# A 16-pair attention stage: the gate's VectorE work spread over five rounds, a table load issued earlier, and the first score tile of a round placed behind the front product

## The chip, the cores and the metric

The kernel runs on one core of a Trainium2 chip. The metric is the device time of one execution in microseconds (us). Each profile is one execution recorded by the hardware profiler; its times count from the span's start.

## The reference

The input is 32 images of 256 channels by 14 x 14. Three blocks follow one another (all f32):

```python
# 1. spectral filter along channels, 1x1 convolution
f = rfft(x over channels) * wfilt;  d = irfft(f)
x = x + gelu(einsum(d, conv_w) + conv_b)
t = x as tokens                                   # (32, 196, 256)
# 2. attention, 16 heads of 16
q, k, v = layernorm(t) @ w_qkv + b_qkv;  q, k = layernorm per head * scale + bias
t = t + softmax(q k^T / 4) v @ w_proj + b_proj
# 3. mixture of experts, top 2 of 8, and a shared expert
xt = layernorm(t)
scores = softmax(xt @ gate_w.T);  w, idx = top_k(scores, 2)
t = t + sum_e w_e * (gelu(xt @ w1[e].T + b1[e]) @ w2[e].T + b2[e])
      + gelu(xt @ sw1.T + sb1) @ sw2.T + sb2
```

The result has the shape of the input.

## The kernel before

`attention` works on 16 pairs of images (392 tokens, four blocks of 98), and at the end `experts` runs the routed experts on sorted tokens. The change touches `attention` alone. There every engine runs the same skeleton, `schedule`: a prologue, 16 iterations, one for each pair (two a pass of a loop, the first and the last ones unrolled), and two drains. An iteration has 16 rounds r = 0 to 15, and in them lies the work of four pairs at once, each at another stage:

- `rounds`: attention of the present pair. PE computes one score product SC0 (line 1024), ACT its exponential (line 661), PE the product with V of the round before (line 1064).
- `tile`: a score product SC1 of the next pair (two a round in rounds 6 to 13), only for the largest score of a row: PE writes SC1 (line 1024), VectorE reduces it to MX (line 835), and the next tile waits for that reduction, as there is one SC1. After tile 15 `centre` turns MX.
- `front`, and `half` as its first part: the stages 0 to 8 of the pair after (transform, convolution, layer norm, Q, K, V). Front 1 (round 4) is the convolution and ends in a Gelu on ACT (line 609); front 3 (round 7) the variance, with XN on VectorE (line 810) behind two activations; half 4 lies in round 8, fronts 4, 5, 6 in rounds 9, 11, 13; front 6 ends in VectorE's copy VS (line 815).
- `burst` (round 4) and `results` (rounds 6 to 9, 11 to 13, 15): the shared expert of a pair two before; `burst` ends with eight Gelus on ACT and `close`, which loads the table of exponential and logarithm again. A `results` is 12 products (line 1133).
- `post`: the gate of the pair before. Round 4 takes statistics (lines 727, 733), ACT forms RSG in round 5. In round 6 VectorE makes the normed tokens XNT in four instructions (line 739), rounds them to f16 as XRH (line 745; the remainder is GpSimd's, line 512, in round 8 of its queue, which waits for nothing else), and then ranks the experts: LG, TOPG, A, Q, LE, A again twice (lines 747 to 763). Round 8 has the ranks, weights and counts (lines 766 to 781). Each instruction counts the semaphore `gstep` up by one, and the waits of the other engines are numbers of that count.

Within a round each engine takes its part in the order in which `schedule` calls it: rounds, turns, post, the first tile, half, front, burst, results, the other tiles. A group of instructions has to wait its turn in its engine's queue, whatever it depends on.

Of the kernel before, what the change touches and what calls it, by code (L numbers as in the profile page):

```python
# [109 lines left out]
def attention(nc, keep, entry_d, ws_d, rows_t, x, filt, cst, conv_wT, conv_b, wqkT, bqk, qk_sb, wv, bv, wp, bp,  # L110
# [3 lines left out]
    with ctx:  # L114
# [129 lines left out]
        def schedule(eng, front, rounds, tile, centre, tail, post, shared_weights, turns, slices, results,  # L244
# [9 lines left out]
            def iteration(j, u, ahead=2):  # L254
                mid = (j, 1) if u == 0 else (j + 1, 0)
                c = 2 * j + u - 2
                fused = not (isinstance(j, int) and 2 * j + u < 2)
                for r in range(STEPS):
                    rounds(r, j, u)
                    if fused and r in (0, 2):  # L260
                        turns(r // 2, c)
                    if not (isinstance(j, int) and 2 * j + u == 0):
                        post(r, c + 1, ahead == 2)
                    tiles = TILES_AT[r] if ahead >= 1 else ()
                    for s in tiles[:1]:
                        tile(s, *mid)
                    if ahead == 2 and r in HALF_AT:
                        half(HALF_AT[r], j + 1, u)
                    if ahead == 2 and r in STAGE_AT:
                        front(STAGE_AT.index(r), j + 1, u)  # L270
                    if r == BURST:
                        burst(c, fused, mid if ahead >= 1 else None)
                        close()
                    if fused and r in RESULT_AT:
                        results(RESULT_AT[r], c)
                    for s in tiles[1:]:
                        tile(s, *mid)
# [172 lines left out]
        def _(pool):  # L450
# [58 lines left out]
            def post(r, b, ahead):  # L509
                if r == 8:  # L510
                    pool.wait_ge(gstep, GSTEPS * b + 13)
                    nc.gpsimd.tensor_tensor(XRH[:, :, C:2 * C], XNT[:], XRH[:, :, 0:C], ALU.subtract).then_inc(pstep, 1)
                if r == 12:
                    pool.wait_ge(counts_out, b + 1)
                    pool.wait_ge(gstep, GSTEPS * b + 27)
                    pool.wait_ge(pstep, PSTEPS * b + 1)
# [40 lines left out]
        def _(act):  # L557
# [10 lines left out]
            def post(r, b, ahead):  # L568
                if r == 2:
                    act.wait_ge(turned, b + 1)  # L570
                    if not (isinstance(b, int) and b == 0):
                        act.wait_ge(gstep, GSTEPS * b - GSTEPS + 12)
                        act.wait_ge(trb_done, b)
# [7 lines left out]
                if r == 7:  # L581
                    act.wait_ge(gstep, GSTEPS * b + 18)
                    nc.scalar.activation(LE[:], LE[:], ACT.Exp).then_inc(astep, 1)
# [5 lines left out]
            def take_logits(b):  # L589
                act.wait_ge(logits, b + 1)  # L590
                if not (isinstance(b, int) and b == 0):
                    act.wait_ge(gstep, GSTEPS * b - GSTEPS + 14)
                nc.scalar.copy(ZL[:], LP).then_inc(logits_out, 1)
# [7 lines left out]
            def front(s, j, u):  # L601
                a = 2 * j + u
                if s == 1:
                    act.wait_ge(conv_done, a + 1)
                    if not (isinstance(a, int) and a < 3):
# [87 lines left out]
        def _(dve):  # L693
# [27 lines left out]
            def post(r, b, ahead):  # L721
                at = lambda k: GSTEPS * b + k
                tt, ts, red = nc.vector.tensor_tensor, nc.vector.tensor_scalar, nc.vector.tensor_reduce
                if r == 4:
# [7 lines left out]
                    for i in range(COMBOS):  # L732
                        nc.vector.bn_aggr(MV[:, i, :], ST[:, i, :]).then_inc(gstep, 1)
                if r == 6:
                    dve.wait_ge(astep, 3 * b + 2)
                    if not (isinstance(b, int) and b == 0):
                        dve.wait_ge(pstep, PSTEPS * b)
                    for i in range(COMBOS):
                        ts(XNT[:, i, :], TR[:, i, :], MV[:, i, 0:1], RSG[:, i:i + 1], ALU.subtract,
                           ALU.mult).then_inc(gstep, 1)  # L740
                    dve.wait_ge(gstep, at(12))
                    if not (isinstance(b, int) and b == 0):
                        dve.wait_ge(x_out, 16 * b)
                        dve.wait_ge(xs_turned, 2 * b)
                    nc.vector.tensor_copy(XRH[:, :, 0:C], XNT[:]).then_inc(gstep, 1)
                    dve.wait_ge(logits_out, b + 1)
                    tt(LG[:], ZL[:].rearrange("p (i e) -> p i e", e=NE), RSG[:].rearrange("p (i o) -> p i o", o=1)
                       .to_broadcast([TT, COMBOS, NE]), ALU.mult).then_inc(gstep, 1)
                    dve.wait_ge(gstep, at(14))
                    red(TOPG[:], LG[:], AX.X, ALU.max).then_inc(gstep, 1)  # L750
# [3 lines left out]
                    tt(Q[:], other, mine, ALU.is_gt).then_inc(gstep, 1)  # L754
                    dve.wait_ge(gstep, at(15))
                    tt(LE[:], LG[:], TOPG[:].rearrange("p (i o) -> p i o", o=1).to_broadcast([TT, COMBOS, NE]),
                       ALU.subtract).then_inc(gstep, 1)
                    dve.wait_ge(gstep, at(17))
                    flat = A[:].rearrange("p i e j -> p i (e j)")
                    tt(flat, flat, keep.TAB[0:TT, T_LOW:T_LOW + NE * NE].rearrange("p (o m) -> p o m", o=1)  # L760
                       .to_broadcast([TT, COMBOS, NE * NE]), ALU.mult).then_inc(gstep, 1)
                    dve.wait_ge(gstep, at(19))
                    tt(A[:], A[:], Q[:], ALU.add).then_inc(gstep, 1)
                if r == 8:
                    dve.wait_ge(gstep, at(20))
                    red(RK[:].rearrange("p (i e) -> p i e", e=NE), A[:], AX.X, ALU.add).then_inc(gstep, 1)
                    dve.wait_ge(astep, 3 * b + 3)
                    red(SUM[:], LE[:], AX.X, ALU.add).then_inc(gstep, 1)
                    dve.wait_ge(gstep, at(21))
                    ts(R16[:, 0:COMBOS * NE], RK[:], 2.0, None, ALU.is_lt).then_inc(gstep, 1)  # L770
                    dve.wait_ge(gstep, at(22))
# [3 lines left out]
                    dve.wait_ge(gstep, at(24))  # L775
                    tt(SV[:, 1, :].rearrange("p (i e) -> p i e", e=NE), LE[:], RCP[:].rearrange("p (i o) -> p i o", o=1)
# [3 lines left out]
                    token = ENTRY[:, :, :, 2:3].rearrange("p c i o -> p c (i o)")  # L780
                    ts(token, token, float(NT), None, ALU.add).then_inc(gstep, 1)
                if r == 13:
                    dve.wait_ge(pstep, PSTEPS * b + 4)
# [116 lines left out]
        def _(pe):  # L900
# [85 lines left out]
            def post(r, b, ahead):  # L986
# [19 lines left out]
                if r == 10:  # L1006
                    if ahead:
                        pe.wait_ge(qk_evac, 8 * b + 28)
                    else:
                        pe.wait_ge(logits_out, b + 1)  # L1010
                        pe.wait_ge(hg_done, FT * b)
                    pe.wait_ge(gstep, GSTEPS * b + 23)
                    n = COMBOS * NE
# [532 lines left out]
```

## Time and profile before

| | us |
|---|---|
| median of 3 runs | 2197.28 |
| lowest and highest | 2189.58, 2199.57 |
| the profiled execution | 2194.75 |
| its span | 2192.6 |
| mean granted clock of TensorE (1 is 2.4 GHz) | 0.917 |
| PE busy in the span | 1812.4 (83%) |
| VectorE (DVE) busy | 1242.0 (57%) |
| ScalarE (ACT) busy | 916.6 (42%) |
| GpSimd (POOL) busy | 859.3 (39%) |

The profile's strip of 40 slices shows two parts: up to about 1540 us the attention with PE at 7 to 8 tenths and a clock that changes between 0.8 and 1.0, and from there the experts with PE at 9 and the clock at 1.0. The page's chain of what ended last reaches back only through the experts, so the attention part is read from the waits and the timelines of one iteration.

### The profile page before, as it was taken

How to read it: one execution, taken by the hardware profiler on the slowest of the kernel's cores; microseconds unless marked ns; L12 is line 12 of the kernel's file. 1: busy time of each engine (PE TensorE's matmuls, PEld its weight loads, DVE VectorE, ACT ScalarE, POOL GpSimd, SP SyncE). 2: the span in 40 equal slices, each digit the busy share in tenths (PEclk: the TensorE clock that was granted, in tenths of full speed). 3: DMA queues.
4: the chain of work that ended last, by engine and by line, in shares of the span. 5: the costliest groups of instructions: out<-in, count | busy, mean ns of one | idle time of the engine just before them, and what ended most of it. 6: DMA issues, size and time to landing. Idle time of an engine off the chain costs nothing. (4 is left out here: it accounts for less than half of the span.)

```text
span 2192.6 us, 44497 instructions
## 1 busy us (share of the span) xinstructions
PE 1812.4 (83%) x14280; PEld 1248.1 (57%) x14280; DVE 1242.0 (57%) x2867; ACT 916.6 (42%) x1526; POOL 859.3 (39%) x955
## 2 busy tenths in 40 slices
PE   4547688787787887888878878788599999999997
PEld 2223345454454553544545545456489999999996
DVE  1245556656555565564755655643366666666665
ACT  1215444444444444444444445453244444444443
POOL 1210131532523415224144153235266555555554
PEclk8769889999998998999999999889799999999999
DMA  3322331331322413223134133210932232222222
GB/s 108 74 38 67 82 90 36 84 81 55 75 60 62 98 40 73 70 68 80 45 75 100 36 66 74 62 45 19 348 55 50 46 50 46 50 48 49 47 50 38
DMA packets 125995, 150.11 MB, mean 68 GB/s; under 512 B 18958, under 2 KB 105026, under 8 KB 125504
## 3 DMA queue, kind: packets, MB, share of 16 engines
q1 hardware_dynamic: 100096, 118.72, 20.9%
q0 software_dynamic: 25792, 29.87, 8.3%
q8 instruction: 79, 1.29, 0.3%
q14 instruction: 28, 0.23, 0.0%
HBM read 90.79 MB, written 58.19 MB: 68 GB/s over the span
## 5 line engine op out<-in xcount | busy, mean ns | idle before, releaser
L661 ACT ACTIVATE PR<-SC 98x784 f32<-98x784 f32 x256 | 211.4, 826 | 459.7 <-PE SC L1024 458.8
L1241 ACT ACTIVATE H<-hp,B1E 128x256 f32<-128x256 f32 x448 | 212.4, 474 | 335.1 <-PE hp L1418 335.0
L835 DVE TENSOR_REDUCE MX<-SC 98x4 f32<-98x784 f32 x256 | 249.2, 974 | 109.3 <-PE SC L1024 108.9
L1418 PE MATMUL hp<-XT,W1H 128*128 128x256 f16 x1792 | 298.2, 274 | 1.3 <-ACT XT L1235 1.3
L1418 PE MATMUL hp<-XT,W1L 128*128 128x256 f16 x896 | 245.0, 273 | 0.0
L1428 PE MATMUL yp<-W2L,HH 128*128 x896 | 244.2, 273 | 0.0
L1428 PE MATMUL yp<-W2H,HH 128*128 x896 | 244.2, 273 | 0.0
L1428 PE MATMUL yp<-W2H,HL 128*128 x896 | 244.2, 273 | 0.0
L1024 PE MATMUL SC<-KS,QS 48*98 48x196 f16 x1024 | 103.9, 285 | 150.0 <-DVE MX L835 146.6
L1303 DVE TENSOR_TENSOR HL<-H,HH 128x256 f16<-128x256 f32 x448 | 191.4, 427 | 15.5
L1376 POOL DMA_INDIRECT out<-Y,DEST x112 | 182.6, 1630 | 30.8 <-issue 16.7
L1418 PEld LDWEIGHTS hp<-XT,W1H 128*128 x1792 | 175.8, 98 | 22.4 <-issue 1.6
L1024 PEld LDWEIGHTS SC<-KS,QS 48*98 48x98 f16 x1024 | 46.1, 129 | 234.5 <-DVE MX L835 203.8
L499 POOL TENSOR_TENSOR LO<-QC,HI 128x784 f16<-128x784 f32 x32 | 58.3, 1822 | 296.3 <-DVE HI L827 296.3
L1120 PE MATMUL F<-XC,S1H 128*128 128x392 f16 x512 | 136.1, 350 | 30.4 <-ACT RQ L609 28.3
L1064 PE MATMUL AV<-PR,V 98*32 98x196 f32 x2048 | 146.8, 360 | 9.0 <-ACT PR L661 9.0
L1133 PE MATMUL AV<-S2H,HHS 128*98 128x256 f16 x512 | 148.6, 290 | 4.3 <-POOL HLS L549 2.9
L517 POOL TENSOR_TENSOR SV<-PFX,CNT 98x32 f32<-98x32 f32 x16 | 4.5, 280 | 366.6 <-ACT PFX L599 366.6
L1133 PE MATMUL AV<-S2L,HHS 128*98 128x256 f16 x512 | 146.4, 286 | 0.0
L1133 PE MATMUL AV<-S2H,HLS 128*98 128x256 f16 x512 | 145.8, 285 | 0.0
L1308 DVE SCALAR_TENSOR_TENSOR Y<-yp,B2E 128x256 f32<-128x256 f32 x112 | 42.4, 420 | 173.5 <-PE yp L1428 173.5
L535 POOL DMA_INDIRECT entry_d<-ENTRY,SLOT x128 | 124.3, 971 | 40.0 <-issue 40.0
(181 smaller groups left out, 3787.4 us busy)
## 6 DMA issues: line engine op xcount, KB each, us to landing
WC<-in_w SPq DMA_DIRECT2D x64, 256.0 KB, 4.1
FL<-in_filt SPq DMA_DIRECT2D x16, 588.0 KB, 7.4
QS<-split_d SPq DMA_DIRECT2D x96, 98.0 KB
KS<-split_d SPq DMA_DIRECT2D x96, 98.0 KB
ws_d<-WCH_H SPq DMA_DIRECT2D x64, 128.0 KB, 1.8
ws_d<-WCH_L SPq DMA_DIRECT2D x64, 128.0 KB, 1.9
X<-in_x SPq DMA_DIRECT2D x16, 392.0 KB, 6.5
split_d<-HI SPq DMA_DIRECT2D x16, 392.0 KB, 3.2
```

The source lines that it names most:

```text
L535: nc.gpsimd.indirect_dma_start(entry_d, bass.IndirectOffsetOnAxis(ap=SLOT[:, k:k + 1], axis=0), ENTRY[:, c, i, 1:3], None).then_inc(sent, 16)
L661: nc.scalar.activation(PR[s % 3].rearrange("p h i n -> p h (i n)"), SC[0][0:TT, :, 0:NT], ACT.Exp, scale=HD ** -0.5).then_inc(ex_done, 1)
L835: nc.vector.tensor_reduce(MX[:, 0:2, 2 * pp:2 * pp + 2, combo], SC[1][0:TT, :, 0:NT].rearrange("p h (i n) -> p h i n", i=2), AX.X, ALU.max ...
L1024: mm = nc.tensor.matmul(slot[0:TT, hh, i * HW:(i + 1) * HW], lhs[r, pair0 + i, at:at + TT], rhs[r, pair0 + i, width:width + HW], start=Tru ...
L1064: mm = nc.tensor.matmul(AV[32 * h:32 * h + 32, 0, quad % 2 * HW:(quad % 2 + 1) * HW], V[u][:, 2 * img + kt, 4 * quad + h, :], PR[p % 3][:, ...
L1120: mm = nc.tensor.matmul(F[:, f % 2, 0:NT], w[:, at], XT[:, x, :], start=(k == 0 and w is S1H and x == k), stop=(k == CT - 1 and w is S1L))
L1133: mm = nc.tensor.matmul(AV[0:TT, 1, t % 2 * C:(t % 2 + 1) * C], h[:, f, t * TT:(t + 1) * TT], w[:, f * C:(f + 1) * C], start=(f == 0 and h ...
L1241: nc.scalar.activation(H[f % 4][:], hp[f % 4][:, 0:SLOTS], ACT.Gelu, bias=bias[:, f:f + 1], scale=1.0 / WSCALE).then_inc(gelu_done, 1)
L1303: nc.vector.tensor_tensor(HL[:, f, :], H[f % 4][:], HH[:, f, :], ALU.subtract).then_inc(hl_done, 1)
L1376: nc.gpsimd.indirect_dma_start(out, bass.IndirectOffsetOnAxis(ap=DEST[:, u, s:s + 1], axis=0), Y[u][:, s, :], None, compute_op=ALU.add).th ...
L1418: mm = nc.tensor.matmul(hp[f % 4][:, 0:SLOTS], w[:, at], XT[:, x, :], start=(k == 0 and w is w1h and x == k), stop=(k == CT - 1 and w is w1l))
L1428: mm = nc.tensor.matmul(yp[s][:, 0:C], h[:, f, s * P:(s + 1) * P], w[:, at], start=(f == 0 and h is HH and w is w2h), stop=(f == FT - 1 an ...
```

## The change

The gate's work of round 6 is dealt out. Round 6 keeps LG, TOPG, A, Q and LE; round 7 gets the two further steps on A and the first two XNT; round 9 the other two XNT; round 10 the rounding to XRH. GpSimd's remainder moves to round 11 of its queue. The counts in the waits follow the new order. The load of the Gelu table is written out ahead of ACT's wait for the convolution. In the rounds with a `results`, the first tile comes behind half, front and burst on every engine. No instruction of arithmetic is added or removed.

```diff
                     tiles = TILES_AT[r] if ahead >= 1 else ()
-                    for s in tiles[:1]:
-                        tile(s, *mid)
+                    if not r in RESULT_AT:
+                        for s in tiles[:1]:
+                            tile(s, *mid)
                     if ahead == 2 and r in HALF_AT:
...
                     if r == BURST:
                         burst(c, fused, mid if ahead >= 1 else None)
                         close()
+                    if r in RESULT_AT:
+                        for s in tiles[:1]:
+                            tile(s, *mid)
                     if fused and r in RESULT_AT:
                         results(RESULT_AT[r], c)
...
             def post(r, b, ahead):                       # GpSimd
-                if r == 8:
-                    pool.wait_ge(gstep, GSTEPS * b + 13)
+                if r == 11:
+                    pool.wait_ge(gstep, GSTEPS * b + 28)
                     nc.gpsimd.tensor_tensor(XRH[:, :, C:2 * C], XNT[:], XRH[:, :, 0:C], ALU.subtract).then_inc(pstep, 1)
...
             def front(s, j, u):                          # ScalarE
                 a = 2 * j + u
                 if s == 1:
+                    nc.scalar.preload_act_table_set("gelu_and_others")
                     act.wait_ge(conv_done, a + 1)
...
+                def normed(first):                       # VectorE, in post
+                    for i in (first, first + 1):
+                        ts(XNT[:, i, :], TR[:, i, :], MV[:, i, 0:1], RSG[:, i:i + 1], ALU.subtract,
+                           ALU.mult).then_inc(gstep, 1)
                 if r == 6:
                     dve.wait_ge(astep, 3 * b + 2)
-                    if not (isinstance(b, int) and b == 0):
-                        dve.wait_ge(pstep, PSTEPS * b)
-                    for i in range(COMBOS):
-                        ts(XNT[:, i, :], TR[:, i, :], MV[:, i, 0:1], RSG[:, i:i + 1], ALU.subtract,
-                           ALU.mult).then_inc(gstep, 1)
-                    dve.wait_ge(gstep, at(12))
-                    if not (isinstance(b, int) and b == 0):
-                        dve.wait_ge(x_out, 16 * b)
-                        dve.wait_ge(xs_turned, 2 * b)
-                    nc.vector.tensor_copy(XRH[:, :, 0:C], XNT[:]).then_inc(gstep, 1)
                     dve.wait_ge(logits_out, b + 1)
...
                     tt(LE[:], LG[:], TOPG[:].rearrange("p (i o) -> p i o", o=1).to_broadcast([TT, COMBOS, NE]),
                        ALU.subtract).then_inc(gstep, 1)
-                    dve.wait_ge(gstep, at(17))
+                if r == 7:
+                    dve.wait_ge(gstep, at(13))
                     flat = A[:].rearrange("p i e j -> p i (e j)")
...
                     tt(A[:], A[:], Q[:], ALU.add).then_inc(gstep, 1)
+                    if not (isinstance(b, int) and b == 0):
+                        dve.wait_ge(pstep, PSTEPS * b)
+                    normed(0)
...
+                if r == 9:
+                    normed(2)
+                if r == 10:
+                    dve.wait_ge(gstep, at(27))
+                    if not (isinstance(b, int) and b == 0):
+                        dve.wait_ge(x_out, 16 * b)
+                        dve.wait_ge(xs_turned, 2 * b)
+                    nc.vector.tensor_copy(XRH[:, :, 0:C], XNT[:]).then_inc(gstep, 1)
```

## Rows read from the trace of the kernel before

**Rows 1.** Waits of PE from 240 to 1400 us: who for whom, total, times, longest.

```profile
PE SC L1024 <- DVE MX L835: 118.9, 83, 7.1
PE F L1120 <- ACT RQ L609: 28.3, 12, 2.6
```

**Rows 2.** PE's timeline, tile 2 of two other iterations: start, duration, instruction, idle before.

```profile
343.22 0.56 PE L1024 MATMUL SC<-KS,QS 48*98 48x196 f16 x4 [6.07 <-DVE MX L835]
...
1305.91 0.56 PE L1024 MATMUL SC<-KS,QS 48*98 48x196 f16 x4 [6.02 <-DVE MX L835]
```

**Rows 3.** PE's timeline, rounds 4 to 10 of one iteration.

```profile
759.93 0.51 PE L1120 MATMUL F<-XC,S1H 128*128 128x392 f16 x2 [2.42 <-ACT RQ L609]
...
771.65 0.37 PE L1024 MATMUL SC<-KS,QS 48*98 48x196 f16 x4
...
779.72 0.56 PE L1024 MATMUL SC<-KS,QS 48*98 48x196 f16 x4 [6.26 <-DVE MX L835]
...
786.81 0.37 PE L1024 MATMUL SC<-QS,KS 49*98 49x196 f16 x4
...
791.05 0.33 PE L1024 MATMUL SC<-QS,KS 49*98 49x196 f16 x4
...
792.29 0.37 PE L1024 MATMUL SC<-KS,QS 48*98 48x196 f16 x4 [0.43 <-DVE MX L835]
...
794.01 0.27 PE L1133 MATMUL AV<-S2H,HHS 128*98 128x256 f16 x1
...
795.62 0.33 PE L1024 MATMUL SC<-QS,KS 49*98 49x196 f16 x4
```

**Rows 4.** VectorE's timeline, rounds 6 and 7 of that iteration, and the copy of round 13.

```profile
771.77 2.55 DVE L739 TENSOR_SCALAR XNT<-TR,MV,RSG 98x256 f32<-98x256 f32 x4
774.36 0.69 DVE L745 CAST XR<-XNT 98x1024 f16<-98x1024 f32 x1
774.97 0.18 DVE L747 TENSOR_TENSOR LG<-ZL,RSG 98x32 f32<-98x32 f32 x1
...
775.29 2.24 DVE L753 TENSOR_TENSOR A<-LG 98x256 f32<-98x256 f32 x1
777.45 0.41 DVE L754 TENSOR_TENSOR Q<-LG 98x256 f32<-98x256 f32 x1
...
777.90 0.42 DVE L760 TENSOR_TENSOR A<-A,TAB 98x256 f32<-98x256 f32 x1
...
778.70 0.97 DVE L835 TENSOR_REDUCE MX<-SC 98x4 f32<-98x784 f32 x1
...
781.22 0.56 DVE L845 TENSOR_TENSOR ON<-OC,OS 128x392 f32<-128x392 f32 x1
...
782.30 0.97 DVE L835 TENSOR_REDUCE MX<-SC 98x4 f32<-98x784 f32 x1
...
812.23 1.22 DVE L815 COPY VS<-F 98x1024 f32<-98x1024 f32 x1 [0.92 <-PE F L928]
```

**Rows 5.** GpSimd's timeline beside them.

```profile
771.93 1.60 POOL L491 TENSOR_TENSOR G<-XC 128x784 f32<-128x784 f32 x1 [1.02 <-DVE XC L806]
775.13 2.12 POOL L512 TENSOR_TENSOR XR<-XNT,XR 98x1024 f16<-98x1024 f32 x1 [1.60 <-DVE XR L745]
```

**Rows 6.** Stretches: length, busy PE, PEld, DVE, ACT, POOL, granted clock, DMA share, GB/s.

```profile
759.90:762.50 2.60, 2.57 (x16) 1.54 (x17) 0.67 (x1) 1.33 (x3) 1.81 (x1) 1.00 0.90 349
779.70:786.10 6.40, 6.38 (x31) 3.82 (x32) 2.98 (x5) 2.06 (x4) 0.00 (x0) 0.50 0.24 79
1282.30:1284.50 2.20, 0.00 (x0) 0.00 (x0) 1.52 (x8) 2.17 (x4) 0.00 (x0) 1.00 1.18 158
1285.00:1288.00 3.00, 3.00 (x11) 1.32 (x9) 0.37 (x1) 0.59 (x1) 2.10 (x2) 0.50 0.56 156
```

**Rows 7.** ACT's timeline, round 4 of the same iteration.

```profile
755.57 0.82 ACT L661 ACTIVATE PR<-SC 98x784 f32<-98x784 f32 x1 [2.64 <-PE SC L1024]
...
757.99 1.28 ACT L609 ACT_TABLE_LOAD   x1
```

More of the change, by code:

```diff
@@ L514, in post @@
                     pool.wait_ge(counts_out, b + 1)
-                    pool.wait_ge(gstep, GSTEPS * b + 27)
+                    pool.wait_ge(gstep, GSTEPS * b + 25)
                     pool.wait_ge(pstep, PSTEPS * b + 1)
@@ L571, in post @@
                     if not (isinstance(b, int) and b == 0):
-                        act.wait_ge(gstep, GSTEPS * b - GSTEPS + 12)
+                        act.wait_ge(gstep, GSTEPS * b - GSTEPS + 27)
                         act.wait_ge(trb_done, b)
@@ L581, in post @@
                 if r == 7:
-                    act.wait_ge(gstep, GSTEPS * b + 18)
+                    act.wait_ge(gstep, GSTEPS * b + 13)
                     nc.scalar.activation(LE[:], LE[:], ACT.Exp).then_inc(astep, 1)
@@ L591, in take_logits @@
                 if not (isinstance(b, int) and b == 0):
-                    act.wait_ge(gstep, GSTEPS * b - GSTEPS + 14)
+                    act.wait_ge(gstep, GSTEPS * b - GSTEPS + 9)
                 nc.scalar.copy(ZL[:], LP).then_inc(logits_out, 1)
@@ L748, in post @@
                        .to_broadcast([TT, COMBOS, NE]), ALU.mult).then_inc(gstep, 1)
-                    dve.wait_ge(gstep, at(14))
+                    dve.wait_ge(gstep, at(9))
                     red(TOPG[:], LG[:], AX.X, ALU.max).then_inc(gstep, 1)
@@ L754, in post @@
                     tt(Q[:], other, mine, ALU.is_gt).then_inc(gstep, 1)
-                    dve.wait_ge(gstep, at(15))
+                    dve.wait_ge(gstep, at(10))
                     tt(LE[:], LG[:], TOPG[:].rearrange("p (i o) -> p i o", o=1).to_broadcast([TT, COMBOS, NE]),
                        ALU.subtract).then_inc(gstep, 1)
-                    dve.wait_ge(gstep, at(17))
+                if r == 7:
+                    dve.wait_ge(gstep, at(13))
                     flat = A[:].rearrange("p i e j -> p i (e j)")
@@ L761, in post @@
                        .to_broadcast([TT, COMBOS, NE * NE]), ALU.mult).then_inc(gstep, 1)
-                    dve.wait_ge(gstep, at(19))
+                    dve.wait_ge(gstep, at(14))
                     tt(A[:], A[:], Q[:], ALU.add).then_inc(gstep, 1)
+                    if not (isinstance(b, int) and b == 0):
+                        dve.wait_ge(pstep, PSTEPS * b)
+                    normed(0)
                 if r == 8:
-                    dve.wait_ge(gstep, at(20))
+                    dve.wait_ge(gstep, at(15))
                     red(RK[:].rearrange("p (i e) -> p i e", e=NE), A[:], AX.X, ALU.add).then_inc(gstep, 1)
@@ L768, in post @@
                     red(SUM[:], LE[:], AX.X, ALU.add).then_inc(gstep, 1)
-                    dve.wait_ge(gstep, at(21))
+                    dve.wait_ge(gstep, at(18))
                     ts(R16[:, 0:COMBOS * NE], RK[:], 2.0, None, ALU.is_lt).then_inc(gstep, 1)
-                    dve.wait_ge(gstep, at(22))
+                    dve.wait_ge(gstep, at(19))
                     nc.vector.reciprocal(RCP[:], SUM[:]).then_inc(gstep, 1)
@@ L774, in post @@
                         ts(MK[:, c, :], RK[:], float(c), None, ALU.is_equal).then_inc(gstep, 1)
-                    dve.wait_ge(gstep, at(24))
+                    dve.wait_ge(gstep, at(21))
                     tt(SV[:, 1, :].rearrange("p (i e) -> p i e", e=NE), LE[:], RCP[:].rearrange("p (i o) -> p i o", o=1)
@@ L1011, in post @@
                         pe.wait_ge(hg_done, FT * b)
-                    pe.wait_ge(gstep, GSTEPS * b + 23)
+                    pe.wait_ge(gstep, GSTEPS * b + 20)
                     n = COMBOS * NE
```

## Prediction

> **What bounds the kernel now.** The page's strip shows PE nearly full in the experts and at 7 to 8 tenths, under a clock that moves, in the attention part; the change lies in the attention part alone, and the chain of what ended last doesn't reach back to it. So I read next for whom PE waits there. One pair leads: PE's score tiles wait for VectorE's reductions, 118.9 us in 83 waits, the longest 7.1; second is the wait of the shared expert's first product for the Gelu, 28.3 us in 12 [rows 1]. The timeline of PE then shows that the first sum is not spread evenly. Twelve iterations have one wait of 6.0 to 6.5 us, always at tile 2 in round 6 (the first and the last of them in [rows 2]), and some five or six of 0.4 to 0.5 us each, such as tile 6's [rows 3]. VectorE's timeline says why: tile 1 is on PE at 771.65, but between 771.77 and 778.70 VectorE works on the gate, and only then reduces it [rows 3, 4]. GpSimd makes it longer: A takes 2.24 us and the equally large Q 0.41, and A lies beside GpSimd's remainder (775.13 to 777.25); the four XNT likewise lie beside GpSimd's square (771.93 to 773.53) [rows 4, 5].
>
> The idle time has a second price. From 779.7 to 786.1 the granted clock is 0.50, which is 1.2 of 2.4 GHz, with PE busy 6.38 of 6.40 us [rows 6]; at the full clock the same work would be some 3.2 us. So one gate costs PE about 6.3 + 3.2 us, and PE bounds nearly everything else in an iteration.
>
> **Round 6.** VectorE starts with LG where XNT stood, at 771.77. A starts 0.32 later (775.29 less 774.97), at 772.09, and is then beside the square, which ends at 773.53. In the trace A ended 0.28 behind the GpSimd instruction beside it (777.53 against 777.25), so here at 773.81. Q starts 0.08 before A's end, Q and LE take 0.45 (777.45 to 777.90), and the reduction starts at 774.18. Tile 2 followed the start of that reduction by 1.02 (778.70 to 779.72), so it comes at 775.20: **4.52 us earlier** [rows 3 to 5]. If A is not held, its start-to-start is some 0.33 as Q's and tile 2 comes 1.4 us earlier still; if it were held longer than the square, nothing here shows by what. I take the held case, the nearer row. PE's idle before tile 2 shrinks from 6.26 to 1.74.
>
> The Trainium skill (SBUF — State Buffer, "Who interferes with whom") says that a VectorE instruction with two SBUF inputs and a GpSimd one that reads SBUF exclude each other for the whole instruction, by order of issue. The trace shows this for A beside the remainder, not yet beside the square; by the rule the time is the held case, without it the rival below.
>
> **Rounds 7 and 8.** From tile 2 to the start of round 9 took 11.33 us (779.72 to 791.05), 7.09 up to round 8 and 4.24 in it [rows 3]. A full round at the full clock is 4.57 in round 9, with 0.43 idle at its first tile, about 0.5 with the overlap that a stop loses: 4.07. At the full clock the 7.09 becomes about 4.08. VectorE's queue in round 7 gets the two steps on A (0.80, from 777.90 to 778.70) behind ON and the weights' low half (1.08), and two XNT [rows 4]. The four took 2.55, of which the square covers up to 1.60; I take 0.33 each, between 0.24 and 0.64. With these 1.45 us, and with XN ahead of tile 3's reduction, round 8's second tile becomes late by an estimated 0.5 (between 0, since PE has its own 4 us of work, and the whole 1.45). Together 4.08 + 4.24 + 0.5 = 8.82: **2.51 earlier**.
>
> **Rounds 9 to 13.** With the first tile behind the front, the reduction of the tile before it (0.97) is covered by 1.4 us of products (tile 6 and the front take 1.72 in round 9, 792.29 to 794.01), and the second tile is covered by the results as before. That saves the 0.5 in rounds 9, 11 and 12: **1.5**. In round 10, whose order stays, the rounding to XRH (0.61 from start to start) comes ahead of tile 8's reduction; half of it finds cover in a wait that is there anyway: **+0.26** (0 to 0.61). In round 13 the copy VS (1.22) now stands ahead of tile 14's reduction, so tile 15 waits instead of tile 14: **+0.11** (-0.5 to +0.8) [rows 3, 4]. The two XNT of round 9 lie in VectorE's idle time before the next reduction: 0, at worst 0.66.
>
> The new waits: XRH waits for the store of the pair before and for its turns, both an iteration old; behind it stands only tile 8's reduction. GpSimd's remainder waits in round 11 for XRH; behind it in GpSimd's queue are the counts of round 12, on SP's queue the store of the rows, and neither is needed before the next iteration. It is 2.12 us beside reductions that read PSUM, and I cost it at nothing.
>
> **Round 4.** The exponential ends at 756.39, the table load starts at 757.99 and takes 1.28 [rows 7]; PE's first product of the shared expert waits 2.42 up to 759.93 [rows 3]. Moved ahead of the wait for the convolution, the load runs 756.4 to 757.7, which is before anything on ACT could use the convolution. **1.30 earlier** (0 if ACT must be empty for longer before it may load). Everything behind (the Gelus, GpSimd's sum, the burst) moves along.
>
> The Trainium skill (ScalarE: Activation LUTs, "What ACT_TABLE_LOAD costs") prices a switch at 1283 ns for the load and about 1380 ns for a drain. The load's 1.28 agrees; a drain isn't seen between the instructions here, but were it to stand before a load that follows an exponential directly, the load would end at 759.05, and the move would save next to nothing: a rival below.
>
> **The sum.** -4.52 - 2.51 - 1.50 + 0.26 + 0.11 - 1.30 = -9.46 us for one iteration, twelve times -113.5. The 7.1 us wait of [rows 1] is a thirteenth in an iteration without a shared expert, and the last iteration with tiles has a shorter one: I take -10 for both together (0 to -19). The remaining 1.74 us before tile 2 can still bring the clock down. In one iteration 2.2 idle us at 1282 were followed by 0.50; in the one of [rows 3] 2.42 were followed by 1.00 [rows 6]. One such stretch costs 1.5 us (3.00 busy us at half clock). Between none and all twelve is 0 to 18; I take 9. From the profiled execution's 2194.75: 2194.75 - 113.5 - 10 + 9 = **2080 us**. That execution lies 2.5 below the median of the runs, well inside their spread of 10.
>
> **Rivals.**
> - *The clock still falls in every iteration.* The idle before tile 2 stays, at 1.74, and the work behind it stays at half clock: 3.2 instead of 0.75 on average, so 2080 - 9 + 38 = 2109 us. For it: 2.2 idle us did it once; against: 2.42 didn't. 0.18.
> - *A is not held by the square.* 13 x 1.4 us and the 9 of the clock less: 2053 us. For it: LG is on VectorE before the square begins; against: A was held by the remainder. 0.10.
> - *The load isn't covered* (the drain above): 13 x 1.25 more, 2096 us. Against: the load here starts right behind the instruction before it. 0.07.
> - *Another wait comes up in a shorter iteration*, in the loads of the stacked Q and K for tile 0 or in a store that XRH waits for, and takes a third of the gain: 2118 us. Nothing in PE's waits points to one now. 0.05.
> - *Slower: VectorE becomes the bound of rounds 7 to 13, and the clock stays at half there.* The reordering puts XN (round 7) and VS (round 13) in front of the reductions, and what was two short waits becomes one long one a round. Seven rounds of 4.1 are 29 us of PE at the full clock and twice that at half; 12 x (29 - 9.5) = +234, about 2430 us. It decides where more than 9.5 of those 29 us of work run at half clock, some two rounds in seven. Against it: rounds with 0.43 idle run at the full clock now, and most of them get less idle. 0.05.
> - The forecast itself: 0.55.
>
> **Range and chances.** 2055 to 2112 takes in the forecast with its unknowns (+-18 for the clock, -9 for the edges), the standing half clock, and the uncovered load; outside remain half of the unheld case, the other wait and the slower case, somewhat under 2 in 10. This kernel can tell about 0.5% (11 us) from no change. All cases but the last are faster by more: faster 0.93, within 0.5% 0.02, slower 0.05.
>
> **What would show it.** Right: PE's longest wait at tile 2 about 1.7 us, with A about 1.7 long beside the square; VectorE's five gate instructions some 2.4 us from LG to the reduction; the granted clock at 1.00 in rounds 7 and 8; no idle at tiles 6, 10 and 12, a short one at tiles 5 and 15; the table load under the convolution, and the wait of the shared expert's first product at 1.1 us. The iterations, on average 87.5 us apart now (343.22 to 1305.91 in eleven steps, [rows 2]), come some 78 apart. Wrong: a wait of 3 us or more at any tile, the clock at 0.50 behind it, or a second table load.

## The result and the profile after

The changed kernel took 2070.77 us (median of four runs, 2063.68 to 2078.16) beside 2197.33: a ratio of 0.943, 95% interval 0.9384 to 0.9477. Run again beside the last experiments it took 2069.15 beside 2194.77, 0.9413 (0.9382 to 0.9444). The forecast was 2080, so the gain is some 125 us where 117 were forecast.

The profiled execution took 2063.68 us, 131 less than the profiled one of before. PE's busy time falls by 37 us, with part of its time at half clock; the larger part of what went is idle time. Engines: busy us, share of the span, instructions.

```profile
PE 1775.5 (86%) x14280; PEld 1219.3 (59%) x14280; DVE 1210.5 (59%) x2867; ACT 915.6 (44%) x1526; POOL 860.7 (42%) x955
```

PE's waits from 240 to 1400 us, to be read beside [rows 1]. (In the changed kernel MX is L847, and the score products are L1036.)

```profile
PE SC L1036 <- DVE MX L847: 51.0, 71, 3.2
PE F L1132 <- ACT RQ L614: 11.5, 12, 1.0
```

The waits for the reductions lost 68 us and the wait for the Gelu 17. The 3.2 lies in the first iteration with a gate, where 7.1 lay. PE's timeline of one iteration, beside [rows 3]:

```profile
704.14 0.51 PE L1132 MATMUL F<-XC,S1H 128*128 128x392 f16 x2 [0.93 <-ACT RQ L614]
...
715.86 0.37 PE L1036 MATMUL SC<-KS,QS 48*98 48x196 f16 x4
719.30 0.37 PE L1036 MATMUL SC<-KS,QS 48*98 48x196 f16 x4 [1.63 <-DVE MX L847]
...
735.03 0.37 PE L1036 MATMUL SC<-KS,QS 48*98 48x196 f16 x4 [0.51 <-DVE MX L847]
...
751.45 0.37 PE L1036 MATMUL SC<-KS,QS 48*98 48x196 f16 x4 [0.46 <-DVE MX L847]
```

Tile 2 waits 1.63 us and not 6.26; tiles 6, 10 and 12 have no wait, tile 8 (round 10) 0.51 and tile 15 (round 13) 0.46. VectorE's timeline says why round 6 is short, beside [rows 4]:

```profile
715.99 0.18 DVE L747 TENSOR_TENSOR LG<-ZL,RSG 98x32 f32<-98x32 f32 x1
716.20 0.19 DVE L750 TENSOR_REDUCE TOPG<-LG 98x4 f32<-98x32 f32 x1
716.31 1.62 DVE L753 TENSOR_TENSOR A<-LG 98x256 f32<-98x256 f32 x1
717.85 0.41 DVE L754 TENSOR_TENSOR Q<-LG 98x256 f32<-98x256 f32 x1
718.18 0.18 DVE L756 TENSOR_TENSOR LE<-LG,TOPG 98x32 f32<-98x32 f32 x1
718.28 0.96 DVE L847 TENSOR_REDUCE MX<-SC 98x4 f32<-98x784 f32 x1
```

From LG to the reduction are 2.29 us where XNT to the reduction were 6.93. A is 1.62 long and ends 0.29 behind GpSimd's square, which is beside it now as the remainder was in [rows 5]:

```profile
716.15 1.49 POOL L495 TENSOR_TENSOR G<-XC 128x784 f32<-128x784 f32 x1 [1.02 <-DVE XC L818]
```

ACT loads the Gelu table right behind the exponential and under the convolution, 1.6 us earlier against the exponential's end than in [rows 7]:

```profile
701.28 0.82 ACT L666 ACTIVATE PR<-SC 98x784 f32<-98x784 f32 x1 [2.64 <-PE SC L1036]
702.12 1.28 ACT L608 ACT_TABLE_LOAD   x1
703.41 0.18 ACT L597 COPY ZL<-F 98x32 f32<-98x32 f32 x1
```

Last the clock, beside [rows 6]: busy time of the engines in a stretch, then the granted clock, DMA share, GB/s.

```profile
704.20:708.60 4.40, 4.40 (x27) 2.56 (x28) 2.20 (x8) 2.39 (x5) 3.39 (x3) 1.00 0.94 327
...
719.30:721.00 1.70, 1.70 (x18) 0.98 (x19) 1.29 (x2) 0.94 (x2) 0.00 (x0) 1.00 0.00 0
721.30:724.20 2.90, 2.90 (x13) 1.58 (x12) 2.46 (x6) 1.12 (x2) 0.00 (x0) 0.50 0.32 103
```

In this iteration the clock still fell behind tile 2's wait of 1.63, from 721.1 on. It did so in 4 of the 12 iterations of this profile, and in 1 of 12 in the profile of the second run; before, in 12 of 12.

A round is best measured from one SC0 product of PE to the next. Means over the twelve iterations that have a shared expert, in us, beside the forecast's steps:

| rounds | before | after | difference | forecast |
|---|---|---|---|---|
| 3, 4 | 18.30 | 16.06 | -2.24 | -1.30 |
| 6 to 8 | 20.07 | 13.31 | -6.76 | -4.52 - 2.51 + 0.75 (clock) |
| 9, 11, 12 | 14.09 | 13.02 | -1.07 | -1.50 |
| 10 | 3.55 | 3.82 | +0.27 | +0.26 |
| 13 | 4.95 | 5.11 | +0.16 | +0.11 |
| the others | 26.68 | 26.57 | -0.11 | 0 |
| an iteration | 87.64 | 77.89 | -9.75 | -8.71 |

Twelve times 9.75 are 117 us; the 14 that are left of the 131 lie outside the twelve (forecast: 10), 3 of them ahead, 8 in the last two iterations, 3 behind.

### The profile page after: what moved, and what is told of

Its sections match the earlier page's. It is cut to its first block and busy times, and to the rows that moved or that the text cites. A ratio compares the mean times of both kernels' runs of the same rounds, so it can differ in the third digit from the quotient of the medians.

```text
span 2061.8 us, 44502 instructions
## 1 busy us (share of the span) xinstructions
PE 1775.5 (86%) x14280; PEld 1219.3 (59%) x14280; DVE 1210.5 (59%) x2867; ACT 915.6 (44%) x1526; POOL 860.7 (42%) x955
## 5 line engine op out<-in xcount | busy, mean ns | idle before, releaser
L847 DVE TENSOR_REDUCE MX<-SC 98x4 f32<-98x784 f32 x256 | 249.0, 973 | 100.1 <-PE SC L1036 99.7
L1036 PE MATMUL SC<-KS,QS 48*98 48x196 f16 x1024 | 99.5, 275 | 83.9 <-DVE MX L847 80.9
L1076 PE MATMUL AV<-PR,V 98*32 98x196 f32 x2048 | 141.1, 348 | 8.7 <-ACT PR L666 8.7
L1036 PEld LDWEIGHTS SC<-KS,QS 48*98 48x98 f16 x1024 | 44.3, 124 | 175.7 <-DVE MX L847 110.2
L516 POOL TENSOR_TENSOR XR<-XNT,XR 98x1024 f16<-98x1024 f32 x16 | 34.0, 2128 | 267.8 <-DVE XR L793 267.8
L1132 PE MATMUL F<-XC,S1H 128*128 128x392 f16 x512 | 130.9, 338 | 14.0 <-ACT RQ L614 11.5
L1145 PE MATMUL AV<-S2L,HHS 128*98 128x256 f16 x512 | 142.1, 277 | 0.0
```

What stands on the lines that cost most here:

```text
L847: nc.vector.tensor_reduce(MX[:, 0:2, 2 * pp:2 * pp + 2, combo], SC[1][0:TT, :, 0:NT].rearrange("p h (i n) -> p h i n", i=2), AX.X, ALU.max ...
L1036: mm = nc.tensor.matmul(slot[0:TT, hh, i * HW:(i + 1) * HW], lhs[r, pair0 + i, at:at + TT], rhs[r, pair0 + i, width:width + HW], start=Tru ...
L1076: mm = nc.tensor.matmul(AV[32 * h:32 * h + 32, 0, quad % 2 * HW:(quad % 2 + 1) * HW], V[u][:, 2 * img + kt, 4 * quad + h, :], PR[p % 3][:, ...
L1132: mm = nc.tensor.matmul(F[:, f % 2, 0:NT], w[:, at], XT[:, x, :], start=(k == 0 and w is S1H and x == k), stop=(k == CT - 1 and w is S1L))
L1145: mm = nc.tensor.matmul(AV[0:TT, 1, t % 2 * C:(t % 2 + 1) * C], h[:, f, t * TT:(t + 1) * TT], w[:, f * C:(f + 1) * C], start=(f == 0 and h ...
```

## The experiments

**The three parts, alone and together.** `e1_deal_only` is the changed kernel without these two edits, and `e4_deal_and_table` without the second alone; `e2_table_only` and `e3_order_only` are the kernel before with one of them, `e9_order_and_table` with both.

```diff
+                    nc.scalar.preload_act_table_set("gelu_and_others")    # e2, e4, e9
                     act.wait_ge(conv_done, a + 1)
...
-                    for s in tiles[:1]:                                   # e3, e9
-                        tile(s, *mid)
+                    if not r in RESULT_AT:
+                        for s in tiles[:1]:
+                            tile(s, *mid)
...
+                    if r in RESULT_AT:
+                        for s in tiles[:1]:
+                            tile(s, *mid)
                     if fused and r in RESULT_AT:
                         results(RESULT_AT[r], c)
```

> The changed kernel with its table load back behind the wait for the convolution and its score tiles back in front of the front product: of the three parts, only VectorE's gate work is dealt over rounds 6 to 10. Theory (the forecast's terms): the dealing alone shortens rounds 6 and 7, from 15.93 us together to some 8.4, and brings round 10's +0.3; the table load costs its 1.49 us in round 4 again and rounds 9, 11 and 12 stay at 4.57, 4.95, 4.95. Gain (7.5 - 0.3 - 0.3) x 12.5 = 86 us and some 10 for the edges and the clock: 2105, between 2095 and 2115. Rival 1 (the order of tiles carries rounds 6 and 7 as well, since without it tile 2 stands in front of the front product): rounds 6 and 7 shrink by less than 5 us, the time is above 2130. Rival 2 (the three parts overlap, each hides what the others leave): within 10 us of the changed kernel, under 2081.

> The kernel before with the table load ahead of the wait for the convolution, nothing else changed. Theory (forecast: the load hides under the convolution, its whole length is saved once an iteration): round 4 goes from 12.83 us to 11.3, the first shared-expert product waits 1.0 us instead of 2.6, and the time falls by 1.3 to 1.5 x 13.5 = 18 to 20 us, to 2178. Rival 1 (the load is queued behind ScalarE's exponential and a wait for its end, so that it ends no earlier): 2197. Rival 2 (the time saved in round 4 is given back in round 6, since VectorE's gate chain starts from the normalisation's statistics and those come no earlier): round 6 grows by what round 4 loses, 2195.

> The kernel before with the first score tile of a round behind the front product, nothing else changed. Theory (forecast): rounds 9, 11 and 12 lose 0.4 us each, round 13 gains 0.1 to 0.2, rounds 6 and 7 are held by VectorE and by the clock as before; -1.0 x 12 to 13 = -12 to -13, so 2185. Rival 1 (the order matters where the products wait, in rounds 6 and 7): these two fall by over 2 us, under 2165. Rival 2 (rounds 9, 11 and 12 shrink only where gate work has left VectorE's queue ahead of them): no change, 2195 to 2200.

> The changed kernel with its score tiles back in front of the front product (gate work dealt, table loaded early). Theory (forecast's terms): rounds 9, 11 and 12 are 0.4 us longer each than in the changed kernel, round 13 is 0.15 shorter, so +1.0 x 12.5 = +12 us: 2083, between 2078 and 2090. Rival 1 (the order gives nothing once VectorE's work is dealt): 2071. Rival 2 (without the order, tile 2 or tile 3 waits for a reduction that VectorE now takes up behind the gate work of rounds 7 and 8): rounds 6 to 8 longer by 1 us or more, above 2095.

> The kernel before with both the early table load and the first score tile behind the front product, VectorE's gate work left in round 6. The order alone had measured 2199.6 beside 2189.8, though its rounds 9, 11 and 12 were 0.38 shorter each, as forecast, and round 13 0.16 longer; in its profile round 4 was 14.4 us in 8 of 12 iterations, where before had 12.8 in most. Theory now: the order's -1.0 us an iteration is real and is eaten by a clock that falls in the 2.6 us in which the first shared-expert product waits for the table; with the table early that wait is 1.0, the clock holds, and the order's gain shows: 2162 - 12 = 2150 (2145 to 2155). Rival 1 (the order costs something besides the clock): 2160 to 2172. Rival 2 (round 4 has its long form from the order itself): round 4 above 13 in most iterations, 2165 or above.

| kernel | us | before beside it | ratio (95%) |
|---|---|---|---|
| dealing alone | 2101.07 | 2189.79 | 0.9591 (0.9557 to 0.9624) |
| table alone | 2162.23 | 2189.79 | 0.9865 (0.9834 to 0.9896) |
| order alone | 2199.58 | 2189.79 | 1.0040 (1.0018 to 1.0062) |
| dealing and table | 2078.95 | 2189.79 | 0.9476 (0.9446 to 0.9505) |
| order and table | 2159.46 | 2191.32 | 0.9867 (0.9835 to 0.9898) |

One of the six executions of dealing and table took 3011.5 us and is not in its ratio; the other five took 2072 to 2080.

The *dealing* is 89 us of the gain by itself, as its theory said: rounds 6 and 7 are 4.34 on average and, at full clock, 4.36 without the order (7.20 in its worst iteration), round 10 is 3.82.

The *table* gave 28 us where 18 to 20 were expected. The wait itself is worth what was forecast, 17.0 us in twelve:

```profile
PE F L1121 <- ACT RQ L610: 11.3, 12, 1.0
```

The rest lies where the clock falls less. In the twelve iterations of the two profiles round 7 went from 6.66 to 6.18 us on average, some 6 us, with less of it at half clock; rounds 0 and 1 from 3.61 and 2.54 to 3.24 and 2.39, another 6; and round 4 gave some 3 more than the wait, since it lost its falls (below) but half clock from round 3 still reaches into it in some iterations. Why less of round 7 is at half clock with the early load, I can't say.

The *order* alone made the kernel 0.4% slower, against its theory, although the rounds that the theory named did what it said: in the twelve iterations rounds 9, 11 and 12 took 4.20, 4.20 and 4.58 in place of 4.57, 4.57 and 4.95, and round 13 5.11 in place of 4.95. PE's short waits are gone; of 83 there remain 47:

```profile
PE SC L1028 <- DVE MX L839: 105.5, 47, 7.1
```

Those rounds gave 11 us in the twelve iterations, and two things took them back. First, the clock in round 4. The first product of the shared expert waits 2.42 us as before, but here the products behind it run at half:

```profile
764.93 0.83 PE L1124 MATMUL F<-XC,S1H 128*128 128x392 f16 x2 [2.42 <-ACT RQ L613]
```

```profile
764.00:764.90 0.90, 0.00 (x0) 0.00 (x0) 0.19 (x3) 0.89 (x3) 0.00 (x0) 0.99 1.03 345
765.00:768.20 3.20, 3.20 (x11) 1.44 (x12) 0.36 (x1) 0.94 (x2) 1.84 (x1) 0.50 0.75 290
```

That makes round 4 1.7 us longer (14.35 against 12.67), in 8 of 12 iterations where before had it in 3; rounds 3 and 4 together are 5 us longer in twelve iterations. Over all profiles with the late load (before and five experiments) the clock fell behind this wait of 2.3 to 2.6 us in 30 of 72 iterations; over the eight profiles with the early load, where the wait is about 1.0, in 0 of 96. That the early load ends these falls is so shown. That the order brings them is not: each count is of one execution, and `e5_clock_kept`, which has the old order, had 8 of 12 too. By the ratios the early load is worth some 30 us alone, 38 beside the order and 25 beside the dealing.

Second, the first two iterations, which have no `results`. There the first tile stands behind the front with nothing behind it to cover its reduction, so that the second tile of a round waits 1.07 us, and in round 13, behind the copy VS, 1.90. In the kernel before, the waits of rounds 9 to 13 there are 0.43 at most. The clock falls behind the last one (PE's next products L987 take 2.91 us, and 1.58 at full clock). Round 13 takes 5.10 in place of 3.64 and round 14 3.97 in place of 2.78.

```profile
291.61 0.37 PE L1028 MATMUL SC<-KS,QS 48*98 48x196 f16 x4 [1.07 <-DVE MX L839]
...
296.71 0.37 PE L1028 MATMUL SC<-KS,QS 48*98 48x196 f16 x4 [1.90 <-DVE MX L839]
...
297.98 2.91 PE L987 MATMUL F<-QSQ,K 128*128 128x392 f32 x4
```

Rounds 5 to 14 of these two together are 99.1 us with the order alone and 87.5 before, 94.5 with order and table against 83.2 with the table alone, 85.8 and 92.3 in the two profiles of the changed kernel against 79.3 without the order. That is why order and table, against its theory, measured like the table alone (Rival 1), although the clock behind the wait in round 4 held: the -0.95 an iteration in rounds 9 to 13 is real, some -11 us, but round 8 takes 2 of it back (4.40 in place of 4.22), and the first two iterations 11. Beside the other two parts the order is worth 10 us by the medians (2069.15 against 2078.95) and 14 by the ratios, about the 12 that were expected. This is a small difference: the intervals of these two ratios only just stand apart (up to 0.9444, and from 0.9446), and that of the first measurement (up to 0.9477) reaches over. Part of it may be the clock in round 7, which fell in 5 of 12 iterations without the order.

**The price of the idle time.** `e5_clock_kept` and `e11_clock_kept_longer` leave VectorE's 7 us where they were and give PE something to do meanwhile.

```diff
+                if k == 0 and not (isinstance(c, int) and c > PAIRS - 4):
+                    for _ in range(20):                                   # 26 in the longer one
+                        nc.tensor.matmul(F[:, 1, NT:512], K[:, IDENT, :], K[:, MEAN, 0:512 - NT], start=True, stop=True)
```

> The kernel before with 20 added products of 128 x 120 in round 6, between TensorE's first output product and tile 2, where it stood idle for 6.26 us; nobody reads their result. Nothing else is changed, VectorE's gate work is where it was. Theory (forecast: in rounds 7 and 8 the cost was the half clock that the idle stretch left behind): round 6 stays at 9.2 us, round 7 falls from 6.7 to about 4.1 with its products at full clock, the time falls by 2.6 x 12 = 31 us and up to 36, to 2155. Rival (round 7 was bound by VectorE's queue, the slow products lay beside it): round 7 stays above 6 us, 2185 to 2195. Rival 2 (the added products lengthen the stretch, since the clock falls after it all the same): above 2195.

> The kernel before with 26 added products that nobody reads in place of 20, so that TensorE's idle time ahead of tile 2 goes from 1.6 to 2.0 us (with 20) to 0.2 to 0.6. With 20 the clock fell in round 7 in 8 of 12 iterations (6.04 us; 4.36 in the other 4), and in round 4 in 9 of 12. Theory (a fall in round 7 needs an idle stretch of over 1 us ahead of it; with 0.96 us in the short-gap kernel there was none in 12): round 7 is 4.36 in all 12, -1.68 x 8 = -13 beside the 2168 of 20 products: 2155. Rival (the clock falls after a stretch of dense work whatever the idle time, so what is kept in round 7 falls in round 4 or 3): rounds 3, 4 or 7 still have the long form in most iterations, 2165 to 2175.

With 20 products: 2168.19 beside 2191.32, 0.9878 (0.9854 to 0.9903), less than expected. An idle stretch of 1.6 to 2.0 us was left, and the clock still fell after it in 8 of 12 iterations (round 7 6.04 or 7.02; 4.36 in the others):

```profile
504.83 4.62 PE L1140 MATMUL F<-K 128*128 128x120 f32 x40
511.45 0.37 PE L1024 MATMUL SC<-KS,QS 48*98 48x196 f16 x4 [2.00 <-DVE MX L835]
```

With 26 the stretch is 0.4 to 0.7, and round 7 is 4.36 in all twelve: 2155.12 beside 2194.77, 0.9812 (0.9784 to 0.9840), the time that its theory gave.

```profile
755.22 5.96 PE L1140 MATMUL F<-K 128*128 128x120 f32 x52
761.65 0.37 PE L1024 MATMUL SC<-KS,QS 48*98 48x196 f16 x4 [0.47 <-DVE MX L835]
```

```profile
761.90:766.20 4.30, 3.87 (x36) 2.42 (x30) 2.94 (x5) 2.06 (x4) 0.00 (x0) 1.00 0.11 34
```

Round 7 gives 28 of the 40 us (6.66 to 4.36, twelve times); most of the others lie in rounds 0 and 1 (2.57 and 2.28 in place of 3.61 and 2.54), where the clock fell less, too. VectorE's queue in round 7 is what it was, so those 28 us were not VectorE's time on the path but the half clock that PE's idle time left behind. The changed kernel has most of them: its rounds 7 and 8 together are 8.97 in place of 10.88, 23 us in twelve iterations. The rival holds in part: with the load still late, the clock fell behind round 4's wait in 8 and 5 of 12 iterations (the expectation's 9 was a miscount by one) where before had 3, and with 26 products rounds 3 and 4 took 11 us back.

**Who holds VectorE in round 6.** `e6_remainder_late` moves GpSimd's remainder down its queue, in the kernel before:

```diff
-                if r == 8:
+                if r == 11:
                     pool.wait_ge(gstep, GSTEPS * b + 13)
```

> The kernel before with GpSimd's remainder of the normalised tiles moved from its place at round 8 in GpSimd's queue to round 11; VectorE's work untouched. Theory (forecast: A took 2.24 us and not 0.41 because of the remainder beside it): if the remainder starts later, A takes 0.41, tile 2's reduction comes 1.8 us earlier, round 6 goes from 9.2 to 7.4, the clock still falls: -1.8 x 12.5 = -23, 2168. Rival 1 (A is slow by its own form): A stays at 2.2, round 6 at 9.2, 2191. Rival 2 (GpSimd's queue has nothing that waits between rounds 8 and 11, so the remainder starts when it did): no change, and A as before.

2191.41 beside 2194.77, 0.9991 (0.9970 to 1.0013): Rival 2. The remainder starts 0.16 us ahead of A as ever, and A takes its 2.24; a place in a queue that waits for nothing is no place in time.

```profile
783.23 2.24 DVE L753 TENSOR_TENSOR A<-LG 98x256 f32<-98x256 f32 x1
```

```profile
783.07 2.12 POOL L512 TENSOR_TENSOR XR<-XNT,XR 98x1024 f16<-98x1024 f32 x1 [1.60 <-DVE XR L745]
```

The next three start from the changed kernel and move VectorE's instructions instead (counts in the waits follow). `e7_short_gap`:

```diff
                     red(TOPG[:], LG[:], AX.X, ALU.max).then_inc(gstep, 1)
...
-                    tt(A[:], other, mine, ALU.is_equal).then_inc(gstep, 1)
-                    tt(Q[:], other, mine, ALU.is_gt).then_inc(gstep, 1)
...
                 if r == 7:
...
+                    tt(A[:], other, mine, ALU.is_equal).then_inc(gstep, 1)
+                    tt(Q[:], other, mine, ALU.is_gt).then_inc(gstep, 1)
...
-                    normed(0)
...
                 if r == 9:
...
+                    normed(0)
                     normed(2)
```

> The changed kernel with its comparison A, held for 1.62 us beside GpSimd's square, and Q moved from round 6 to 7, where GpSimd has no tensor work beside them, and all four normalised tiles XNT in round 9; 13 of 31 steps renumbered. Theory: round 6 loses the 1.4 to 1.6 us in which TensorE waits for tile 2's reduction, A takes 0.41 us in round 7 in place of half of XNT, round 9 becomes 0.2 to 0.4 longer, and the clock no longer falls in round 7 of every third iteration (4 x 1.6 us less); (1.45 - 0.3) x 12.5 + 5 = 19 us: 2052, between 2044 and 2060. Rival (VectorE's queue is the bound of rounds 7 to 9, what leaves round 6 comes back there): 2066 to 2075.

2055.93 beside 2191.32, 0.9391 (0.9363 to 0.9419), within the range expected, but with an interval that overlaps the changed kernel's (0.9382 to 0.9444), and round 6 lost 0.67 and not 1.5. A takes 0.42 in round 7; in its stead the small LE, 0.18 in the changed kernel, is held for the rest of the square:

```profile
703.24 1.26 DVE L752 TENSOR_TENSOR LE<-LG,TOPG 98x32 f32<-98x32 f32 x1
704.42 0.96 DVE L847 TENSOR_REDUCE MX<-SC 98x4 f32<-98x784 f32 x1
...
707.82 0.42 DVE L757 TENSOR_TENSOR A<-LG 98x256 f32<-98x256 f32 x1
```

```profile
702.96 1.49 POOL L495 TENSOR_TENSOR G<-XC 128x784 f32<-128x784 f32 x1 [1.02 <-DVE XC L818]
```

Tile 2's wait was 0.7 to 0.96 here, and the clock fell in round 7 in none of 12. Round 9 took the two further XNT for nothing (4.20).

`e8_spread_late` also clears rounds 8, 10 and 13: RCP, MK, SV and ENTRY leave round 8, XRH round 10, all for round 11.

```diff
-                if r == 10:
-                    dve.wait_ge(gstep, at(27))
+                if r == 11:
+                    dve.wait_ge(gstep, at(22))
...
                     nc.vector.tensor_copy(XRH[:, :, 0:C], XNT[:]).then_inc(gstep, 1)
+                    dve.wait_ge(gstep, at(17))
+                    nc.vector.reciprocal(RCP[:], SUM[:]).then_inc(gstep, 1)
...
-                    if r in RESULT_AT:
+                    if r != 13 and r in RESULT_AT:
                         for s in tiles[:1]:
                             tile(s, *mid)
```

> As the kernel with the short gap, and besides: the reciprocal, MK, SV, ENTRY and the copy into XRH in round 11, and round 13's score tile in front of the front product again. Theory: round 8 loses the four to six small instructions of 0.18 us (4.57 back to 4.2), round 13 its 0.16, round 10 its 0.3, round 11 has room for them: -0.9 x 12 beside the other kernel, 2040, between 2032 and 2050. Rival 1 (GpSimd's remainder and its three gate operations become late with what they wait for, and round 13's reduction of Z with them): round 13 or 14 longer by 1 us or more, 2060 or above. Rival 2 (rounds 8, 10 and 13 are bound elsewhere): as the kernel with the short gap.

2075.90 beside 2191.32, 0.9465 (0.9441 to 0.9488): slower than the one before it. Rounds 8, 10 and 13 fell to 4.23, 3.55 and 4.95 as its theory said, but round 11 rose from 4.20 to 5.75. The place was near Rival 1's, the cause another: SV now met the remainder that XRH had just released, and was held for 2.13 us in place of 0.19.

```profile
836.10 2.13 DVE L788 TENSOR_TENSOR SV<-LE,RCP 98x32 f32<-98x32 f32 x1
```

```profile
836.04 2.15 POOL L516 TENSOR_TENSOR XR<-XNT,XR 98x1024 f16<-98x1024 f32 x1 [19.50 <-DVE RCP L784]
```

The reduction behind SV came late by as much, and tile 11 waited for it. Behind this new wait the clock fell in 4 of 12 iterations, in which round 12 took 6.16 in place of 4.58.

```profile
839.25 0.37 PE L1036 MATMUL SC<-KS,QS 48*98 48x196 f16 x4 [1.49 <-DVE MX L847]
```

`e10_gap_closed` keeps every such instruction clear of both. It has A and Q in round 7 and the four XNT in round 9, as `e7_short_gap` has, and round 13's tile in front, as `e8_spread_late` has; besides, it puts LE in round 7 (its exponential in ACT's round 8), SUM, RCP, MK, SV and ENTRY in round 10, XRH alone in round 11.

> The changed kernel once more, on the chip of the next three kernels, so that they can be compared with it directly: 0.943 of before, 2066 beside 2191.

> The kernel with the short gap, in which LE took the place of A as the instruction held by GpSimd's square (1.26 us in round 6, and 0.18 when nothing holds it): LE goes to round 7 and its exponential to round 8, SUM, RCP, MK, SV and ENTRY to round 10, the copy into XRH to round 11, and round 13's score tile stands in front of the front product. Theory (one instruction of VectorE with two SBUF inputs waits for GpSimd's square, whichever comes first; without one, tile 2's reduction starts about 1.1 us earlier): round 6 falls from 3.74 to about 3.0, where the output products end, round 8 from 4.60 to 4.25, round 13 from 5.11 to 4.95; round 7 may gain 0.2 from LE; -1.0 x 12.5 = -13 beside the short gap: 2043 beside before's 2191, ratio 0.932. Rival 1 (the reduction is held by the square itself): round 6 stays at 3.7. Rival 2 (VectorE is bound over rounds 7 to 10, what leaves 6 and 8 comes back in 7 and 10): within 5 us of the short gap, 2051 to 2061.

2043.84 beside 2194.77, 0.9298 (0.9271 to 0.9324), and 25 us under the changed kernel on the same chip (2069.15): the best of all. Round 6 is 2.72 in every iteration, round 7 3.99, round 8 4.25, round 13 4.95. In VectorE's queue only a reduction stands beside the square now, and it takes its usual time:

```profile
709.33 0.18 DVE L750 TENSOR_REDUCE TOPG<-LG 98x4 f32<-98x32 f32 x1
709.44 0.98 DVE L848 TENSOR_REDUCE MX<-SC 98x4 f32<-98x784 f32 x1
...
713.11 0.18 DVE L753 TENSOR_TENSOR LE<-LG,TOPG 98x32 f32<-98x32 f32 x1
713.22 0.42 DVE L757 TENSOR_TENSOR A<-LG 98x256 f32<-98x256 f32 x1
```

```profile
709.27 1.49 POOL L495 TENSOR_TENSOR G<-XC 128x784 f32<-128x784 f32 x1 [1.03 <-DVE XC L819]
```

That excludes Rival 1: what the square holds is the VectorE instruction with two SBUF inputs beside it, not the reduction from PSUM. Two tensors as inputs aren't the whole condition: in the kernel before, one of the four XNT, which read one tensor and two numbers a partition, takes 1.58 us beside the square in 13 of 16 iterations, and the others 0.41 (the shortest, the median and the longest of 64, in ns, are in this line).

```profile
L739 DVE TENSOR_SCALAR XNT<-TR,MV,RSG x64: 399/406/1586, 248.1 to 1495.2; 98x256 f32<-98x256 f32 x64
```

And A, with 0.42 in these three kernels, isn't slow by its form.

## Why the prediction came out nearly right, step by step

- **Round 6** went as worked out: LG to the reduction 2.29 us (2.41 forecast), A held by the square, PE idle 1.63 (1.74). The Trainium skill's rule (SBUF — State Buffer, "Who interferes with whom"), that a VectorE instruction with two SBUF inputs and a GpSimd one that reads SBUF contend, was the held case; the traces agree, for A at 1.62 us and then for LE at 1.26 and SV at 2.13 once they stood there.
- **Rounds 7 and 8**: 3.99 and 4.57 where the clock held, 8.56 together; from tile 2 on, as the forecast counts, 8.74 against 8.82. That PE's half clock was the cost there, and not VectorE, is shown by the longer of the two clock experiments. Where the clock still falls, the two rounds are 5.57 and 4.23, so one fall costs 1.24 (1.5 forecast).
- **Rounds 9 to 13**: -0.38 three times (-0.5 forecast), +0.27 and +0.16 as forecast. What failed is the count of where this step applies: I summed it over twelve iterations and looked at no others. In the first two, without `results`, the same edit costs 7 to 13 us.
- **Round 4** was under-sized: -1.49 (in the iterations without a fall, 12.83 to 11.34) against -1.30, since the copy ZL found cover as well. What I left out is the clock behind the wait for the Gelu: I had priced falls behind the new wait in round 6 only. The shorter wait in round 4 ends falls that before had in 3 of 12 iterations. In the profiled pair rounds 3 and 4 gave 11 us more than their step: 2 from ZL, 5 from three falls of 1.7 in round 4, and some 3 from a long fall in round 3, of which the execution of before happened to have two and the one of after one; that last part is luck.
- **The load under the convolution**: the Trainium skill's drain (ScalarE: Activation LUTs, "What ACT_TABLE_LOAD costs") is not seen here: the load starts 0.02 us behind the exponential, takes 1.28, and the copy ZL starts 0.01 behind it.
- **The clock in round 7**: I took half of the twelve falls as the likeliest, 9 us. The profiles had 4 and 1, so 5 us and 1.
- **The sum** came closer than its terms. The profiled pair differs by 131 us where 115 were forecast: 11 more in rounds 3 and 4, 6 more in rounds 6 to 8, 4 more outside the twelve iterations, but 5 less in rounds 9, 11 and 12. And the 10 for the iterations outside came near in part by luck, since the order took some 7 us there in this execution (85.8 against 79.3) that I had put at nothing.
- **The rivals**: a clock that falls in every iteration, an A that isn't held, a load that isn't covered, another wait, and VectorE as the bound all failed on the rows above. One sign of being wrong came once, outside the twelve: in the first iteration with a gate tile 2 waits 3.17 us, and from 250.1 to 256.5 the granted clock is 0.50; before, it waited 7.1 there. Of the last rival a piece was there: the order does put VectorE's reductions on the path where no `results` cover them.

Left open: why less of round 7 is at half clock with the early load alone, and why the same wait of 2.4 us is followed by a fall in one iteration and not in another. The order limited to iterations that have `results` was not tried; by the rounds of the first two iterations I estimate some 10 us more.

## What to carry to other kernels

Count a long wait on PE twice, once as idle time and once as the slow products behind it, and look for both at every wait that an edit shortens or leaves. Before moving VectorE's work, see what GpSimd runs at that time: an instruction of 0.2 us with two SBUF inputs costs 2 us in the wrong place, and moving the long one away only hands the wait to the next. An order that is covered by the work behind it needs that work in every iteration, the first and last ones too.

## What the runs showed of the hardware

How often the granted clock fell followed the length of the idle stretch ahead of it, but not strictly. Behind tile 2's wait in round 6 it fell in 12 of 12 iterations at 6.0 to 6.5 us (five kernels), in 8 of 12 at 1.6 to 2.0, in 5, 4, 3 and 1 of 12 at 1.4 to 1.7 (four profiles), and in none at under 1 us (four kernels). Behind round 4's wait of 2.3 to 2.6 us it fell in 2 to 8 of 12, in kernels that are the same in that round, and behind one of 0.9 to 1.0 in none of 96.

A short wait alone is no safeguard: in `e10_gap_closed` the clock fell in round 3 in 6 of 12 iterations, where the longest of PE's waits in the 6 us before was 0.9 to 1.0. What decides there, no run here was made to show.

In the four cases shown, a VectorE instruction with two SBUF inputs that stood beside GpSimd's square or its remainder ended with it, whatever its own length: 0.42 became 2.24 and 1.62, 0.18 became 1.26, 0.19 became 2.13, and so in every iteration where the two met. One XNT, with a single tensor as input, was held likewise. The reduction from PSUM beside the same square kept its 0.98, and TOPG, a reduction from SBUF, its 0.18.
